# Context stage of a four-layer decoder: stacked key parts, swapped operands in the sums, alternating sequences

## The diff under test

The features' contraction of 128 rows holds eight heads of 16. Now it holds four heads twice: 64 rows of the high key part and the same 64 heads' low part. Two matmuls, with the high and the low part of the weight, give 256 features; before, three gave 512. Key evictions work on 64 partitions at a time, and VectorE writes the low part to the other half. In the sums the features are stationary and the values move, each head pair into 33 columns of bank 7, so the zeroing, the copy and the turn are gone and VectorE reads bank 7 directly. In the scores and the readout the two sequences of a pair, which use different halves of the array's columns, alternate matmul by matmul.

```diff
 scores(n):
                 for k in range(2):
                     pe.wait_ge(t_in[k], DMA * (n + 1))
-                    for m in range(3):
-                        for c in range(DC):
+                for m in range(3):
+                    for c in range(DC):
+                        for k in range(2):
                             ins = pe.matmul(ps[k * SP:(k + 1) * SP, m, 0:KN], q_pair[:, c, k * SP:(k + 1) * SP],
                                             ctx_t[:, k, c, m * KN:(m + 1) * KN],
-                                            start=(c == 0), stop=(c == DC - 1))
+                                            start=(c == 0), stop=(c == DC - 1), skip_group_check=True)
 attend(n):
-                turn_sums(2 * n)
...
-                for k in range(2):
-                    for t in range(KT):
+                for t in range(KT):
+                    for k in range(2):
                         ins = pe.matmul(ps[k * SP:(k + 1) * SP, 2, 0:D], prob_t[:, t, k * SP:(k + 1) * SP],
...
 features(b, t):
-                    for y, (k, wt) in enumerate(split(k_parts, wf_parts)):
-                        ins = pe.matmul(ps[0:KP, 4 + m % 3, :], k[:, g, t * KP:(t + 1) * KP], wt[:, :],
-                                        start=(y == 0), stop=(y == 2))
+                    for j in range(2):
+                        for y, wt in enumerate((wf_hi, wf_lo)):
+                            ins = pe.matmul(ps[0:KP, 4 + m % 3, j * FQ:(j + 1) * FQ],
+                                            k_stack[:, 2 * g + j, t * KP:(t + 1) * KP], wt[:, :],
+                                            start=(y == 0), stop=(y == 1))
 add_sums(b, t):
                 for p in range(HP):
-                    r = (p % 2) * SP
-                    ins = pe.matmul(ps[r:r + VW, 7, (p // 2) * P:(p // 2 + 1) * P], v_aug[:, t // 2 % 2, t % 2, p, :],
-                                    feat[:, t % 2, p // 4, (p % 4) * P:(p % 4 + 1) * P],
-                                    start=False, stop=False, skip_group_check=True)
+                    ins = pe.matmul(ps[:, 7, p * VW:(p + 1) * VW], feat[:, t % 2, p // 4, (p % 4) * P:(p % 4 + 1) * P],
+                                    v_aug[:, t // 2 % 2, t % 2, p, :],
+                                    start=(t == 0 and p == 0), stop=(t == KT - 1), skip_group_check=True)
 sequence(b), TensorE:
                 keys(b)
-                pe.wait_ge(sum_sb, Z + b)
-                pe.matmul(ps[:, 7, :], zero[0:1, 0:P], zero[0:1, :], start=True, stop=True,
-                          skip_group_check=True)
+                pe.wait_ge(sum_kept, Z + b)
 pair's end, TensorE:
-                turn_sums(2 * n + 1)
 sequence(b), ScalarE:
-                    act.activation(k_hi[:, e // 3, (e % 3) * KN:(e % 3 + 1) * KN], ps[:, 4 + e % 3, 0:KN],
-                                   ACT.Identity, bias=b_k[:, e // 3:e // 3 + 1]).then_inc(k_hi_ready, 1)
+                    for j in range(2):
+                        own = slice(j * SP, (j + 1) * SP)
+                        act.activation(k_stack[own, 2 * (e // 3) + j, (e % 3) * KN:(e % 3 + 1) * KN],
+                                       ps[own, 4 + e % 3, 0:KN], ACT.Identity,
+                                       bias=b_k[own, e // 3:e // 3 + 1]).then_inc(k_hi_ready, 1)
...
-                act.copy(sums_sb[:, :], ps[:, 7, :]).then_inc(sum_sb, 1)
 sequence(b), VectorE:
-                    dve.wait_ge(k_hi_ready, Z + 6 * b + e + 1)
-                    dve.scalar_tensor_tensor(k_lo[:, e // 3, at], ps[:, 4 + e % 3, 0:KN],
-                                             b_k[:, e // 3:e // 3 + 1], k_hi[:, e // 3, at].bitcast(F32),
-                                             ALU.add, ALU.subtract).then_inc(k_lo_ready, 1)
+                    for j in range(2):
+                        dve.wait_ge(k_hi_ready, Z + 12 * b + 2 * e + j + 1)
+                        own, other = slice(j * SP, (j + 1) * SP), slice((1 - j) * SP, (2 - j) * SP)
+                        ins = dve.scalar_tensor_tensor(k_stack[other, 2 * (e // 3) + j, at], ps[own, 4 + e % 3, 0:KN],
+                                                       b_k[own, e // 3:e // 3 + 1],
+                                                       k_stack[own, 2 * (e // 3) + j, at].bitcast(F32),
+                                                       ALU.add, ALU.subtract)
+                    ins.then_inc(k_lo_ready, 1)
...
-                turned_sums = ps[:, 3, :].rearrange("p (h w) -> p h w", w=SP)
+                turned_sums = ps[:, 7, 0:HP * VW].rearrange("p (h w) -> p h w", w=VW)
```

More of the change, by code:

```diff
@@ L790 @@
 FG = 512
+FQ = 256
 F32R = mybir.dt.float32r
@@ L825, in memory_attention_and_features @@
         w_v = sb("w_v", [P, DC, D])
-        w_kf = sb("w_kf", [P, FG])
+        w_kf = sb("w_kf", [P, FQ])
         wk_hi, wk_lo = wk_parts = parts("wk", [P, DC, D])
         wv_hi, wv_lo = wv_parts = parts("wv", [P, DC, D])
-        wf_hi, wf_lo = wf_parts = parts("wf", [P, FG])
+        wf_hi, wf_lo = parts("wf", [P, FQ])
         b_k = sb("b_k", [P, 2])
@@ L832, in memory_attention_and_features @@
         mask_now = sb("mask_now", [KP, KT])
-        zero = sb("zero", [1, 512])
         q_pair = sb("q_pair", [P, DC, P])
@@ L842, in memory_attention_and_features @@
         prob_t = sb("prob_t", [KP, KT, P])
-        k_hi, k_lo = k_parts = parts("k", [P, 2, LK])
+        k_stack = sb("k_stack", [P, 4, LK], F32R)
         feat = sb("feat", [KP, 2, 2, FG])
         v_aug = sb("v_aug", [KP, 2, 2, HP, VW])
-        sums_sb = sb("sums_sb", [P, 512])
         sem = core.sem
@@ L852, in memory_attention_and_features @@
                  "kt_mm", "k_hi_ready", "k_lo_ready", "v_mm", "v_sb",
-                 "feat_mm", "feat_act", "feat_dve", "sum_mm", "sum_sb", "sum_turned", "sum_kept")
+                 "feat_mm", "feat_act", "feat_dve", "sum_mm", "sum_kept")
         (r_in, mask_in, w_hi_ready, w_lo_ready, t_hi_ready, t_lo_ready, q_staged,
@@ L856, in memory_attention_and_features @@
          kt_mm, k_hi_ready, k_lo_ready, v_mm, v_sb,
-         feat_mm, feat_act, feat_dve, sum_mm, sum_sb, sum_turned, sum_kept) = (
+         feat_mm, feat_act, feat_dve, sum_mm, sum_kept) = (
             sem("c_" + n) for n in names)
@@ L902, in _ @@
         def _(pe):
-            for s in (score_mm, turned, out_mm, kt_mm, v_mm, feat_mm, sum_mm, sum_turned):
+            for s in (score_mm, turned, out_mm, kt_mm, v_mm, feat_mm, sum_mm):
                 pe.sem_inc(s, Z)
@@ L929, in attend @@
                     ins.then_inc(turned, 1)
-                turn_sums(2 * n)
                 pe.wait_ge(turned_sb, Z + 3 * n + 3)
                 pe.wait_ge(r_in, 2 * DMA * (n + 1))
-                for k in range(2):
-                    for t in range(KT):
+                for t in range(KT):
+                    for k in range(2):
                         ins = pe.matmul(ps[k * SP:(k + 1) * SP, 2, 0:D], prob_t[:, t, k * SP:(k + 1) * SP],
-                                        ctx_r[:, k, t, :], start=(t == 0), stop=(t == KT - 1))
+                                        ctx_r[:, k, t, :], start=(t == 0), stop=(t == KT - 1),
+                                        skip_group_check=True)
                 ins.then_inc(out_mm, 1)
@@ L956, in values @@
             def values(b, t):
-                if t == 0:
-                    pe.wait_ge(sum_kept, Z + b)
                 pe.wait_ge(v_sb, Z + 2 * (KT2 * b + t // 2))
@@ L1020, in _ @@
                 sequence(2 * n + 1)
-                turn_sums(2 * n + 1)
         @block.scalar
         def _(act):
-            for s in (exped, turned_sb, t_hi_ready, k_hi_ready, feat_act, sum_sb):
+            for s in (exped, turned_sb, t_hi_ready, k_hi_ready, feat_act):
                 act.sem_inc(s, Z)
@@ L1056, in sequence @@
                         .then_inc(feat_act, 1)
-                act.wait_ge(sum_mm, Z + KT * (b + 1))
-                act.wait_ge(sum_turned, Z + b)
-                act.copy(sums_sb[:, :], ps[:, 7, :]).then_inc(sum_sb, 1)
             def pair(n, last):
@@ L1080, in _ @@
             core.ln_vector(dve, link, k_ln)
-            link(dve.memset(zero[:, :], 0.0))
             link(dve.memset(kv_sums[:, :, :, :], 0.0))
@@ L1146, in sequence @@
                                       ALU.max).then_inc(feat_dve, 1)
-                dve.wait_ge(sum_turned, Z + b + 1)
-                turned_sums = ps[:, 3, :].rearrange("p (h w) -> p h w", w=SP)
+                dve.wait_ge(sum_mm, Z + KT * (b + 1))
+                turned_sums = ps[:, 7, 0:HP * VW].rearrange("p (h w) -> p h w", w=VW)
                 dst = kv_sums[:, bass.ds(b, 1), :, :].rearrange("p a h w -> p (a h) w")
@@ L2525, in block_diagonal @@
         return out.reshape(P, FG)
-    out["c_w_kf"] = block_diagonal(a["L2_xattn_Wkf"])
+    four = block_diagonal(a["L2_xattn_Wkf"])[0:SP, 0:FQ]
+    out["c_w_kf"] = np.concatenate([four, four])
     out["l_w_q"] = chunks(a["L2_xattn_Wq"].T)
```

## The program it belongs to

```python
# memory attention
scores = jnp.einsum('bsd,bmd->bsm', hidden_states, memory_tokens) * scale
scores = jnp.where(memory_mask[:, None, :], scores, neg_inf)
attn = jax.nn.softmax(scores, axis=-1)
readout = jnp.einsum('bsm,bmd->bsd', attn, memory_tokens)
# linear attention, key side: 16 heads of 16, 64 features a head
k = heads(key, Wk, bk, Sk)
v = heads(value, Wv, bv, Sk)
k_prime = jax.nn.relu(jnp.einsum('bhnd,fd->bhnf', k, Wkf))
k_prime = k_prime * attention_mask[:, None, :, None]
kv = jnp.einsum('bhnf,bhne->bhfe', k_prime, v)
k_sum = jnp.sum(k_prime, axis=2)
```

## Where the time went without the edit

| what | reading |
| --- | --- |
| median of three runs | 1911.51 us |
| profiled execution, span | 1913.5 us |
| TensorE busy over the span | 1701.6 us (89%) |
| the stage, 255 to 750 us: TensorE busy | 475.05 of 495 us |
| VectorE, ScalarE busy there | 197.18 and 128.68 us |
| granted TensorE clock there | 0.98 |
| scores of one pair (L915), 24 records | 9.98 us |
| zeroing of bank 7 (L1006), 2 records | 1.12 us |
| copy and turn of the sums at a pair's end, last sum to last turn | 493.87 to 495.28 us |

### Profiler output for the unedited kernel

How to read it: one execution, slowest core, us unless ns; L and a number is a source line. 1 busy time by engine, 2 the same in 40 slices (tenths; PEclk the granted TensorE clock), 3 DMA queues, 4 the chain that set the end, 5 groups by cost and what they waited for, 6 DMA issues and landing times. The chain is left out here.

```text
span 1913.5 us, 28262 instructions
## 1 busy us (share of the span) xinstructions
PE 1701.6 (89%) x10518; PEld 1375.9 (72%) x10518; DVE 1004.8 (53%) x1534; ACT 666.6 (35%) x1165; POOL 157.2 (8%) x138
## 2 busy tenths in 40 slices
PE   6777789999999998796874789999999999998998
PEld 3455557677677676685564679999989999876997
DVE  4553453343433435878445755555645655435665
ACT  2343132222322223242331334544444444323443
POOL 2330000000000001517000000000000000000000
PEclk9998889999999998897886899999999999998999
DMA  4110151002111003231101300110110111012331
GB/s 151 50 49 0 47 184 71 32 33 97 37 41 58 2 1 103 68 93 48 32 1 54 98 33 33 42 57 33 54 45 33 53 45 55 1 55 89 109 112 58
DMA packets 27776, 108.00 MB, mean 56 GB/s; under 512 B 5670, under 2 KB 7846, under 8 KB 23142
## 3 DMA queue, kind: packets, MB, share of 16 engines
q1 hardware_dynamic: 24486, 98.24, 15.2%
q0 software_dynamic: 2624, 7.77, 1.4%
q10 hardware_dynamic: 560, 0.46, 0.1%
HBM read 106.00 MB, written 0.46 MB: 56 GB/s over the span
## 5 line engine op out<-in xcount | busy, mean ns | idle before, releaser
L1813 PE MATMUL psum<-a_r_hi,a_p_store 125*128 125x256 f32 x1344 | 259.9, 279 | 4.0 <-issue 3.3
L1813 PEld LDWEIGHTS psum<-a_r_hi,a_p_store 125*128 125x128 f32 x1344 | 216.1, 188 | 10.8 <-issue 3.9
L2087 DVE TENSOR_TENSOR a_p_store<-psum,a_p_store 125x512 fp32r<-125x512 f32 x168 | 116.2, 692 | 162.9 <-ACT a_p_store L1961 162.9
L1961 ACT CAST a_p_store<-psum 125x512 fp32r<-125x512 f32 x168 | 98.6, 587 | 290.6 <-PE psum L1829 290.5
L1813 PE MATMUL psum<-a_r_lo,a_p_store 125*128 125x256 f32 x672 | 186.4, 277 | 0.0
L1055 ACT ACTIVATE c_feat<-psum 125x512 f32<-125x512 f32 x96 | 57.4, 598 | 237.2 <-PE psum L978 237.2
L1790 PE MATMUL psum<-a_t_hi,a_q_hi 128*128 128x500 f32 x336 | 131.5, 447 | 2.9 <-issue 2.9
L1813 PEld LDWEIGHTS psum<-a_r_lo,a_p_store 125*128 125x128 f32 x672 | 126.8, 189 | 6.2
L1145 DVE TENSOR_SCALAR c_feat<-psum 125x512 f32<-125x512 f32 x96 | 66.4, 692 | 108.3 <-PE psum L978 108.3
L2065 DVE TENSOR_REDUCE a_neg_max<-psum 128x1 f32<-128x1500 f32 x56 | 96.4, 1721 | 30.2 <-DVE a_inv L2079 20.9
L2260 PE MATMUL psum<-m_w_hi,m_hid_hi 128*128 128x256 f32 x256 | 81.1, 317 | 29.4 <-DVE m_hid_lo L2420 29.3
(11 more groups left out here) (344 smaller groups left out, 3702.9 us busy)
## 6 DMA issues: line engine op xcount, KB each, us to landing
m_w<-in_m_pack SPq DMA_DIRECT2D x64, 448.0 KB, 3.4
c_ctx_t<-in_ctx_t SPq DMA_DIRECT2D x8, 1500.0 KB, 6.3
c_ctx_r<-in_ctx_r SPq DMA_DIRECT2D x8, 1500.0 KB
a_raw<-in_ctx_t SPq DMA_DIRECT2D x8, 1500.0 KB
a_raw<-in_ctx_r SPq DMA_DIRECT2D x8, 1500.0 KB
a_w<-in_a_w SPq DMA_DIRECT2D x32, 256.0 KB, 2.7
w_o<-in_w_o SPq DMA_DIRECT2D x1, 2048.0 KB, 17.2
f_w<-in_f_w SPq DMA_DIRECT2D x2, 1024.0 KB, 5.9
```

The costliest lines, as they stand in the source:

```text
L1813: ins = pe.matmul(ps[:, 7, 0:D], p[:, t, :], v[:, t, :], start=(t == 0 and m == 0), stop=(t == KT - 1 and m == 2))
L1961: act.copy(p_hi[:, 4 * u:4 * u + 4, :].rearrange("p t n -> p (t n)"), ps[0:KP, 6, :]).then_inc(p_hi_ready, 1)
L2087: dve.tensor_tensor(p_lo[:, p4, :].rearrange("p t n -> p (t n)"), ps[0:KP, 6, :], p_hi[:, p4, :].rearrange("p t n -> p (t n)").bitcast(F32 ...
```

## Measured

The edit cost 0.69% of the run time.

The changed kernel took 1924.18 us (median of 13 runs, 1915.11 to 1936.39) against 1910.09 us for the kernel before (13 runs, 1903.28 to 1917.71): a ratio of 1.0069, 95% interval 1.0047 to 1.0091. It is slower by about 0.7%, inside the predicted range and on the side that had the largest chance.

A forecast was written before the change was run, and what follows sets the result against it. TensorE's own steps were taken to set the changed stage's time; -42 + 77 - 38 - 12 + 18 = +3 us gave 1915 us, range 1885 to 1945, with chances faster 0.31, within 0.5% 0.31, slower 0.38.

The forecast's parts named there:

- Sums limited by the weight load: Sums: 16 records, each loading 125 stationary and moving 33 columns, at 0.107 us: 1.71 us plus 0.1 hand-over, not 1.00.
- Features and sums together: Per tile of 96: features' matmuls 0.94 us in place of about 1.38, -42 us in all; longer sums, +77 us.
- Alternating sequences: Readout and scores, near 10 us each, fall to about 5.2 when array halves alternate: 8 x -4.7 = -38 us.
- The wait for the low key parts: VectorE's 737 ns operation issued twelve times a sequence, not six; features wait about 1.5 or 3 us: +18 us.
- The clock: The features' wait was priced at +18 us; the sum had no term for a slower TensorE clock behind it.
- the zeroing of bank 7 and the turn of the sums: Both go from the stage: 8 x -0.85 and 4 x -1.2, together -12 us.

## Looking back

### Why the prediction was right

The main cause: swapping the operands of the sums made them 0.71 us longer in each of 96 tiles, 1.71 us in place of 1.00, and that used up what the shorter features, the alternating sequences and the lost zeroing gave. With the sums alone put back the changed kernel fell from 1924 to 1862 us, 2.4% below the kernel before (ratio 0.9756, 0.9725 to 0.9786). With the sums alone swapped the kernel before rose from 1909 to 1963 us. The forecast was 1915 us, a sum of +3 us; measured were about +14. The direction of every term held, and the sizes compare so:

- **Sums limited by the weight load: right.** The prediction took the step of a record, the distance between the starts of neighbours, from a later product with 128 stationary and 17 moving columns, 0.214 us at a granted clock of 0.50, and halved it to 0.107. The trace shows 0.106. (The prediction counts 125 stationary columns; the rows show 125 keys and 128 columns, which changes nothing in the sum.) With only 64 of the 128 stationary columns the step was 0.06 us; with 66 moving columns in place of 33 it was 0.108. So the stationary side sets it and the moving columns hide behind the load. The Trainium skill's page "TensorE: Matmul & The Clock Gate", section "LDWEIGHTS (loading the stationary operand)", puts a load at its columns divided by 1.2, in nanoseconds; by that 128 columns are 107 ns, which the trace agrees with, and 64 are 53, against 60 here. The page's formula has no clock in it; at the granted clock of 0.50 the product above took 0.214 us a record, so the figure holds here for the full clock only.
- **Features and sums together: 22 us too dear.** Expected were 2.96 us for one tile (features 1.15, sums 1.81), measured 2.73 (1.02 and 1.71), against 2.59 before. The forecast kept a hand-over of 0.2 us in the features and 0.1 in the sums; less than 0.1 is left. In the changed kernel the sums follow the last feature matmul by 0.12 us, its plain step; with the old sums put back they follow it by 0.22. The eviction that they need had by then been over for 1.3 us (392.46 + 0.69 = 393.15 against 394.49), so waiting for it is not the reason. With 64 stationary columns, half of the array's, in the changed kernel the gap is back at 0.21 (400.74 to 400.95). There the sums are both narrower and shorter, and no run parts the two, so why the hand-over comes stays open. The net of features and sums is thus 96 x 0.14 = +13 us and not +35.
- **Alternating sequences: expected -38 us, measured -28.** The forecast had each of four readouts and four scores fall from near 10 us to 5.2. The readout went from 39.0 to 23.3 us and the scores from 42.4 to 29.7. The scores follow an idle stretch at the loop's turn and begin at the lower clock, so alternation gives them its full worth only at the end. These loads of one pair's scores in the changed kernel show it (start us, us; two records in a row):

```profile
502.36 0.27 PEld L915 LDWEIGHTS psum<-c_ctx_t,c_q_pair 128*64 128x64 f32 x2 [0.56 <-issue]
503.19 0.27 PEld L915 LDWEIGHTS psum<-c_ctx_t,c_q_pair 128*64 128x64 f32 x2 [0.56 <-issue]
...
504.92 0.16 PEld L915 LDWEIGHTS psum<-c_ctx_t,c_q_pair 128*64 128x64 f32 x2 [0.26 <-issue]
505.34 0.16 PEld L915 LDWEIGHTS psum<-c_ctx_t,c_q_pair 128*64 128x64 f32 x2 [0.26 <-issue]
```

Two records take 0.83 us at the lower clock and 0.42 later. The scores of the first pair also wait for both sequences' context now, 6.05 us idle against 2.47 before.

- **The wait for the low key parts: right.** Because VectorE makes them in twice as many operations, the forecast had the features wait 18 us; measured were 19.1 us in eight waits, one a sequence, four of 3.3 us and four of 1.5. VectorE's operation took 737 ns on 64 partitions as on 128.
- **The clock: missed.** The prediction priced the wait by its idle time. Behind two of the four long waits TensorE ran some 10 us at half clock (1.2 GHz of 2.4), behind the other two less: the granted clock of the 10 us that follow was 0.53, 0.83, 0.51 and 0.83. Matmuls that nobody reads, put into the wait, brought the stage's clock from 0.93 to 0.96 and the kernel from 1924 to 1909 us. Leaving out half of the low parts cut the waits by 11 us and the time by 26, some 15 us more than idle time. The two measurements agree on about 15 us, so the waits caused it.

So the mechanism was right, and that the total came so near is partly luck: features and sums were overpriced by 22 us, while the alternation was overvalued by 10, the clock left out at 15, and the first scores' longer wait at 4, and these errors largely cancel. The measured pieces, +13 - 28 - 12 + 19 + 15 + 4, give +11 us; the profiled stage grew by 9.9, and the medians by 14. The -12 for the zeroing of bank 7 and the turn of the sums, which are gone, is the estimate of the prediction; it wasn't measured by itself.

### What to carry to other kernels

In plain float32, try the narrow operand as the stationary one when the other is four times as wide: 33 stationary and 128 moving columns in alternating halves of the array took 1.00 us for 16 records, 128 stationary and 33 moving 1.71. The Trainium skill's page "TensorEngine Tiling (Array Packing)", section "When to Use Tiling", advises that swap, with column tiling, for a right operand of at most 64 columns; the kernel before had it, the change undid it, and putting it back was worth 62 us here. Price an idle stretch of TensorE by the clock after it as well: here eight waits of 19 us in all cost about 15 us more. And count what an eviction split by partitions costs: VectorE needed 737 ns for 500 columns on 64 partitions as on 128, so two halves took twice as long.

### What the runs showed of the hardware

- The first wait of 3.25 us of idle TensorE was followed by about 1.3 us at full clock and then by about 10 us at the lower one, all of it busy. Waits of 1.0 us in its place, in the kernel with half of the low parts, were followed by 10 us at a granted clock of 1.00 each time, and the sums behind the first of them took 1.97 and 1.87 us, as long as at full clock. With the old sums put back the four longest waits were 2.0 us, and the 10 us behind each had a clock of 0.83.
- The slow stretch behind equal waits was not equally long. These are the 10 us behind the four long waits (3.3 us each), first in the changed kernel, then in the one with 66 moving columns in each record of the sums (window, us, busy time of PE, PEld, DVE, ACT and POOL, then the granted clock):

```profile
268.00:278.00 10.00, 10.00 (x52) 10.00 (x50) 2.44 (x7) 1.79 (x3) 0.00 (x0) 0.53 0.29 117
395.00:405.00 10.00, 10.00 (x77) 10.00 (x75) 3.02 (x7) 2.24 (x4) 0.00 (x0) 0.83 0.01 2
521.00:531.00 10.00, 10.00 (x50) 10.00 (x50) 2.37 (x5) 1.71 (x3) 0.00 (x0) 0.51 0.01 2
647.50:657.50 10.00, 10.00 (x77) 10.00 (x75) 2.97 (x6) 2.39 (x4) 0.00 (x0) 0.83 0.01 2
```
```profile
270.00:280.00 10.00, 10.00 (x76) 10.00 (x75) 3.14 (x7) 2.10 (x4) 0.00 (x0) 0.83 0.29 121
393.50:403.50 10.00, 10.00 (x76) 10.00 (x76) 3.22 (x7) 2.07 (x4) 0.00 (x0) 0.83 0.01 2
516.50:526.50 10.00, 10.00 (x74) 10.00 (x75) 3.54 (x7) 1.79 (x3) 0.00 (x0) 0.83 0.01 2
642.00:652.00 10.00, 10.00 (x62) 9.99 (x61) 2.85 (x5) 1.78 (x3) 0.00 (x0) 0.66 0.01 2
```

- Behind the first wait, the first sums with 33 moving columns took 3.46 us and the next 2.47 us or more; with 66 they took 2.78 and the one seen next 1.90:

```profile
267.34 0.38 PE L977 MATMUL psum<-c_wf_hi,c_k_stack 128*125 128x256 f32 x1 [3.25 <-DVE c_k_stack L1115]
269.91 3.46 PE L988 MATMUL psum<-c_v_aug,c_feat 125*128 125x33 f32 x16
...
277.58 2.47 PE L988 MATMUL psum<-c_v_aug,c_feat 125*128 125x33 f32 x16
```
```profile
269.52 0.38 PE L977 MATMUL psum<-c_wf_hi,c_k_stack 128*125 128x256 f32 x1 [3.25 <-DVE c_k_stack L1116]
272.20 2.78 PE L989 MATMUL psum<-c_v_aug,c_feat 125*128 125x66 f32 x16
277.23 1.90 PE L989 MATMUL psum<-c_v_aug,c_feat 125*128 125x66 f32 x16
```

Again the changed kernel comes first. The one with 66 moving columns was 11 us faster (1913 against 1924) at the same step and the same 19.1 us of wait. Its clock was higher in every run: 0.933 to 0.938 over the whole kernel, against 0.923 to 0.932. But two of the changed kernel's own four waits were also followed by 0.83, so that the moving columns brought the clock back sooner is not shown; why it was higher stays open, and no run tried it by itself.
